# Attention scores as eight 32x64 array tiles side by side in four shared PSUM banks, with the maximum added row-tiled, in a straight program, and x normalised on GpSimd

## The diff under test

Scores and shifted scores of a whole unit now share four PSUM banks, `ps_w`, where there were two pairs. A product has 128 moving columns, and eight of them, four row groups by two column halves, are issued one after another; row group g writes to bank g. The maximum is added by four products with 32 rows of contraction, each into its own bank, and `halves` is built for that on GpSimd. Per step the order on TensorE is: scores of unit j; output heads of j - 3; weighted values of j - 2; transposes of j + 3; output projection of j - 3; gate of j + 2; transpose of the maxima of j; shifted scores of j - 1; transposes of the weighted sums of j - 2; value, query and key projections of j + 2. The loops are gone: each engine's program is written out for all steps. GpSimd normalises x, which ScalarE did. The order of the heads in the query and key weights is adapted to the new layout.

```diff
+                for part in range(2):
+                    for g in range(GROUPS):
+                        rows = halves[32 * g:32 * (g + 1), part, :]
+                        pool.wait_ge(halves_chain, 1 + 2 * part)
+                        nc.gpsimd.affine_select(out=rows, in_=rows, compare_op=ALU.is_ge, fill=0.0, base=2 * SEQ * part,
+                                                pattern=[[1, P]], channel_multiplier=-SEQ)
+                    nc.gpsimd.drain().then_inc(halves_chain, 1)
+                    for g in range(GROUPS):
+                        rows = halves[32 * g:32 * (g + 1), part, :]
+                        pool.wait_ge(halves_chain, 2 + 2 * part)
+                        nc.gpsimd.affine_select(out=rows, in_=rows, compare_op=ALU.is_ge, fill=0.0, base=SEQ - 1 - 2 * SEQ * part,
+                                                pattern=[[-1, P]], channel_multiplier=SEQ)
+                    nc.gpsimd.drain().then_inc(halves_chain, 1)
...
-        shift = sb("shift", [P, 2, UNIT_TILES, 2, 512], F32R)
-        prob_t = sb("prob_t", [P, UNIT_TILES, 2, PER_TILE, SETS, SEQ])
+        shift = sb("shift", [P, 2, 512], F32R)
+        prob_t = sb("prob_t", [P, GROUPS, UNIT_TILES, PER_TILE, 2, SEQ])
...
-        ps_s = psum("ps_s", 2)
-        ps_st = psum("ps_st", 2)
+        ps_w = psum("ps_w", GROUPS)
...
+                def by_head(i, left, right, first, last):
+
+                    s = i % UNROLL
+                    for m in range(SEQS):
+                        at = slice(m * SEQ, (m + 1) * SEQ)
+                        for h2 in range(2):
+                            for g in range(GROUPS):
+                                rows = slice(32 * g, 32 * (g + 1))
+                                done = nc.tensor.matmul(ps_w[h2 * SEQ:(h2 + 1) * SEQ, g * 512 + m * P:g * 512 + (m + 1) * P],
+                                                        qk_t[rows, s, left, at], qk_sets[rows, s, h2:SETS:2, right, at],
+                                                        start=first, stop=last or m == SEQS - 1)
+                    return done
+
+                def step(j):
+                    i = j
+                    if on(i):
+                        wait(pe, qk_landed[i % UNROLL], landed(i, UNROLL, SETS))
+                        wait(pe, exp_done, 2 * (i - 1))
+                        by_head(i, 0, 1, True, True).then_inc(scores_done, 1)
+                    i = j - 3
+                    if on(i):
+                        wait(pe, heads_ready, i + 1)
+                        wait(pe, turned_taken, upto(j + 3))
+                        for k in range(UNIT_TILES):
+                            last = nc.tensor.transpose(ps_turn[:, k * P:(k + 1) * P], heads_out[:, i % 2, k, :], t.ident[:, :])
+                        last.then_inc(heads_t_done, 1)
+                    i = j - 2
...
+                    i = j - 2
+                    if on(i):
+                        wait(pe, exp_done, 2 * (i + 1))
+                        wait(pe, av_taken, i)
+                        wait(pe, v_taken, i + 1)
+                        for m in range(SEQS):
...
+                                        prob_t[:, hp // 2, k, b, hp % 2, :], start=True, stop=True)
+                        last.then_inc(pv_done, 1)
...
+                    i = j + 3
+                    if on(i):
+                        wait(pe, normed_ready, i + 1)
+                        wait(pe, turned_taken, i)
+                        wait(pe, out_t_ready, j - 2)
+                        wait(pe, top_split, j)
                         if gated:
...
+                    i = j
+                    if on(i):
+                        wait(pe, top_ready, 2 * (i + 1))
+                        nc.tensor.transpose(ps_turn[0:32, 0:P], top[:, i % 2, :, :].rearrange("p h a -> p (h a)"),
+                                            t.ident[:, :]).then_inc(top_turned, 1)
+                    i = j - 1
+                    if on(i):
+                        wait(pe, shift_landed[i % 2], landed(i, 2, 4))
+                        wait(pe, top_ready, 2 * upto(j + 1))
+                        for g in range(GROUPS):
+                            rows = slice(32 * g, 32 * (g + 1))
+                            nc.tensor.matmul(ps_w[:, g * 512:(g + 1) * 512], t.halves[rows, :], shift[rows, i % 2, :], start=True, stop=False)
+                        by_head(i, 1, 0, False, False).then_inc(shifted_done, 1)
+                    i = j - 2
...
+                        last.then_inc(v_done, 1)
+                        wait(pe, heads_ready, j - 1)
+                        wait(pe, qk_taken, i)
...
+                for j in range(-5, N + 4):
+                    step(j)
...
-                    i, s = j + 3, (u + 3) % UNROLL
-                    if on(i):
-                        wait(act, offset_ready, i + 1)
-                        wait(act, in_t_done, i - 1)
-                        for k in range(UNIT_TILES):
-                            last = nc.scalar.activation(normed[:, s % 2, 0, k, :], t.x[:, span(i * UNIT_TILES + k, P)], ACT.Identity,
-                                                        scale=rstd[:, s, 0, k:k + 1], bias=offset[:, s, 0, k:k + 1])
-                        last.then_inc(x_normed, 1)
-                    i, s = j + 1, (u + 1) % UNROLL
...
+                    i = j - 1
+                    if on(i):
+                        wait(act, shifted_done, i + 1)
+                        wait(act, pv_done, i)
+                        for half in range(2):
+                            nc.scalar.activation(prob_t[:, 2 * half:2 * half + 2, :, :, :, :].rearrange("p g k b m q -> p (g k b m q)"),
+                                                 ps_w[:, half * 1024:(half + 1) * 1024], ACT.Exp).then_inc(exp_done, 1)
...
+                        for n in range(NORMS):
+                            for k in range(UNIT_TILES):
+                                src = ctx_in[:, s, k, :] if n else t.x[:, span(i * UNIT_TILES + k, P)]
+                                last = nc.gpsimd.tensor_scalar(normed[:, i % 2, n, k, :], src, rstd[:, s, n, k:k + 1],
+                                                               offset[:, s, n, k:k + 1], ALU.mult, ALU.add)
+                        last.then_inc(normed_ready, 1)
...
-                def maximum(i, s, k):
-                    wait(dve, scores_done, 2 * i + k + 1)
-                    wait(dve, top_turned, i - 1)
-                    nc.vector.tensor_reduce(out=top[:, s % 2, k, :], in_=ps_s[:, :].rearrange("p (a q) -> p a q", q=SEQ),
-                                            op=ALU.max, axis=AX.X).then_inc(top_ready, 1)
...
+                        wait(dve, scores_done, i + 1)
+                        wait(dve, top_turned, i - 1)
+                        for half in range(2):
+                            nc.vector.tensor_reduce(out=top[:, i % 2, half, :],
+                                                    in_=ps_w[:, half * 1024:(half + 1) * 1024].rearrange("p (a q) -> p a q", q=SEQ),
+                                                    op=ALU.max, axis=AX.X).then_inc(top_ready, 1)
```

More of the change, by code:

```diff
@@ L191, in prepare @@
         cols = sb("cols", [P, 11])
-        halves = sb("halves_raw", [P, P])
+        halves = sb("halves_raw", [P, 2, P])
         rows = sb("rows", [P, 2, P])
@@ L268, in _ @@
                 nc.gpsimd.memset(t.zero[:, :], 0.0)
+                nc.gpsimd.memset(halves[:, :, :], 1.0).then_inc(halves_chain, 1)
                 pool.wait_ge(zeros_ready, 1)
@@ L322, in _ @@
                 s = float(HEAD_DIM) ** -0.5
[L324 to L329, removed]
                 for g in range(11):
@@ L354, in _ @@
                 nc.vector.tensor_copy(t.qk_bias[:, 1, 1:2], cols[:, 8:9]).then_inc(chain, 1)
-                dve.wait_ge(chain, 4)
+                dve.wait_ge(chain, 2)
                 nc.vector.tensor_scalar(t.qk_bias[:, 0, 0:1], sums[:, 1:2], s, None, ALU.mult)
                 nc.vector.tensor_copy(vb_wide[:, :, :], vb[:, :].unsqueeze(2).to_broadcast([P, 2, P])).then_inc(value_bias_ready, 1)
+                dve.wait_ge(halves_chain, 5)
+                nc.vector.tensor_tensor(t.halves[:, :], halves[:, 0, :], halves[:, 1, :], ALU.add)
                 dve.wait_ge(hi_taken, 12)
@@ L380, in attention, with on, upto, landed @@
     N = T // UNIT_TILES
-    steps = Steps(N, lead=4, lag=5, unroll=UNROLL)
-    on = steps.on
     wq, wk, wv, wo = (t.wa[:, layer, n, :] for n in range(4))
     NORMS = 2 if gated else 1
+    SEQS = UNIT_TILES * PER_TILE
+    def on(i):
+        return 0 <= i < N
+    def upto(count):
+        return min(count, N)
+    def landed(i, slots, copies):
+        return 16 * copies * (i // slots + 1)
     with ExitStack() as ctx:
@@ L490, in _ @@
             def _(pe):
[L491 to L512, removed]
@@ new lines, in step @@
+                    if on(j) or on(j + 2):
+                        wait(pe, turned_taken, upto(j + 4))
+                        wait(pe, out_t_ready, j - 2)
```

(172 more changed lines are left out.)

290 lines of the change are left out of this document (66 added, 224 removed).

## The computation

```python
x = x + xattn0(layernorm(x), ctx)   # layer norms of query, context and result, sigmoid gate
x = x + ffn0(layernorm(x))          # 128 -> 512 (silu gate) -> 512 -> 512 -> 128
x = x + xattn1(layernorm(x), ctx)
x = x + ffn1(layernorm(x))          # 128 -> 512 (relu) -> 128

# inside an attention, for each sequence of 64 queries and 64 keys
scores = einsum('bqhd,bkhd->bhqk', q, k) / sqrt(8)
attn = softmax(scores, axis=-1)
out = einsum('bhqk,bkhd->bqhd', attn, v) @ Wo + bo
```

## Where the time went without the edit

| | before |
|---|---|
| time, median of three runs | 1246.75 us |
| profiled execution: its own time / its span | 1249.84 us / 1248.0 us |
| TensorE busy | 1147.7 us (92%) |
| VectorE busy | 713.6 us (57%) |
| ScalarE busy | 795.6 us (64%) |
| GpSimd busy | 258.4 us (21%) |
| mean granted TensorE clock, share of full speed | 0.957 |

### One profiled run, no edit

How to read it: one execution, slowest core, us unless ns; L and a number is a source line. 1 busy time by engine, 2 the same in 40 slices (tenths; PEclk the granted TensorE clock), 3 DMA queues, 4 the chain that set the end, 5 groups by cost and what they waited for, 6 DMA issues and landing times. The chain is left out here.

```text
span 1248.0 us, 34741 instructions
## 1 busy us (share of the span) xinstructions
PE 1147.7 (92%) x12859; PEld 804.4 (64%) x12859; DVE 713.6 (57%) x1898; ACT 795.6 (64%) x1475; POOL 258.4 (21%) x512
## 2 busy tenths in 40 slices
PE   3499999999998499999999998499999999997998
PEld 2256666666665377888887876256666666656886
DVE  3346666666655557676666754144444444436995
ACT  2255556665554488888888886165555555546886
POOL 2643333333320100000000000522111112101110
PEclk9599999999999599999999999599999999998999
DMA  8311111111110000000000000111111111100111
GB/s 225 96 43 44 44 43 41 39 39 41 38 31 6 2 1 1 0 0 0 0 0 0 0 0 1 35 52 44 48 42 41 45 46 43 45 14 1 42 37 57
DMA packets 56370, 41.35 MB, mean 33 GB/s; under 512 B 19857, under 2 KB 45201, under 8 KB 56273
## 3 DMA queue, kind: packets, MB, share of 16 engines
q1 hardware_dynamic: 54048, 39.62, 10.5%
q0 software_dynamic: 352, 0.27, 0.3%
q10 hardware_dynamic: 1872, 0.14, 0.1%
HBM read 16.93 MB, written 4.19 MB: 17 GB/s over the span
## 5 line engine op out<-in xcount | busy, mean ns | idle before, releaser
L629 ACT ACTIVATE prob_t<-ps_st 128x1024 f32<-128x1024 f32 x128 | 131.0, 1023 | 144.1 <-PE ps_st L510 144.1
L928 PE MATMUL g_ps<-g_h_lo,w_hi 128*128 128x512 f32 x512 | 206.7, 404 | 0.0
L929 PE MATMUL g_ps<-g_h_hi,w_hi 128*128 128x512 f32 x512 | 202.3, 395 | 0.0
L776 DVE TENSOR_REDUCE top<-ps_s 128x16 f32<-128x1024 f32 x128 | 156.7, 1225 | 54.6 <-PE ps_s L497 46.0
L1144 DVE TENSOR_TENSOR g_h_lo<-g_h,g_h_hi 128x512 fp32r<-128x512 f32 x192 | 132.5, 690 | 92.3 <-ACT g_h_hi L1092 88.3
L497 PE MATMUL ps_s<-qk_sets,qk_t 32*64 32x256 f32 x2048 | 143.5, 395 | 4.4 <-DVE top L776 3.0
L510 PE MATMUL ps_st<-qk_sets,qk_t 32*64 32x256 f32 x2048 | 139.8, 387 | 0.0
L1092 ACT ACTIVATE g_h_hi<-g_h 128x512 fp32r<-128x512 f32 x192 | 121.3, 632 | 18.5 <-DVE g_h L1154 14.5
L130 POOL TENSOR_TENSOR front_rstd<-front_spread,minus_half 128x4 f32<-128x4 f32 x32 | 33.3, 1041 | 404.6 <-DVE front_spread L123 404.6
L928 PEld LDWEIGHTS g_ps<-g_h_lo,w_hi 128*128 128x128 f32 x512 | 97.1, 190 | 22.8
L929 PEld LDWEIGHTS g_ps<-g_h_hi,w_hi 128*128 128x128 f32 x512 | 97.1, 190 | 20.9
(11 more groups left out here) (179 smaller groups left out, 2120.4 us busy)
## 6 DMA issues: line engine op xcount, KB each, us to landing
qk_sets<-qk_t SPq DMA_DIRECT2D x256, 64.0 KB, 1.9
ctx_in<-in_ctx SPq DMA_DIRECT2D x32, 128.0 KB, 2.4
ctx_in<-in_ctx_t SPq DMA_DIRECT2D x32, 128.0 KB, 2.3
out_x<-x_res SPq DMA_DIRECT2D x16, 256.0 KB, 2.3
raw_mid<-in_L_ffn_h_w SPq DMA_DIRECT2D x2, 1024.0 KB, 16.0
shift<-minus_top_hi SPq DMA_DIRECT2D x128, 8.0 KB, 1.9
shift<-minus_top_lo SPq DMA_DIRECT2D x128, 8.0 KB, 1.9
x_res<-in_x SPq DMA_DIRECT2D x2, 512.0 KB, 8.7
```

Source lines behind the costliest of these rows:

```text
L629: nc.scalar.activation(prob_t[:, k, :, :, :, :].rearrange("p h b m q -> p (h b m q)"), ps_st[:, :], ACT.Exp).then_inc(exp_done, 1)
L776: nc.vector.tensor_reduce(out=top[:, s % 2, k, :], in_=ps_s[:, :].rearrange("p (a q) -> p a q", q=SEQ), op=ALU.max, axis=AX.X).then_inc(to ...
L928: nc.tensor.matmul(out, w_hi, x_lo, start=first and w_lo is None, stop=False)
L929: return nc.tensor.matmul(out, w_hi, x_hi, start=False, stop=last)
```

## Measured

Run time went down by 4.6%.

The kernel after the change takes 1190.37 us, the median of four runs (1185.69 to 1194.20); the kernel before took 1247.09 us in four runs beside it. The ratio is 0.9542, with a 95% interval of 0.9518 to 0.9566. The profiled execution has a span of 1190.0 us.

A forecast was written before the change was run, and what follows sets the result against it. The prediction took TensorE to bound both attentions; savings of 32 x 1.2 us in layer 1 and 32 x 1.1 us in layer 0, 74 us, less a few us given back, led to 1175 us, between 1110 and 1240.

The forecast's parts named there:

- TensorE bounds both attentions: Both attentions: TensorE is the limit, at 10.0 us a unit in layer 1 and about 11.1 us in layer 0.
- 35 us forecast for that layer: Layer 0 attention: 32 units each save 1.1 us, from about 11.1 us to 10.0 us.
- Eight tiles at the pace of the narrow products: Scores and shifted scores: 64 instructions at 20.5 ns take 1.3 us, saving 0.9 us in each of two passes.
- 0.8 us saved on the addition: Adding the maximum, 1.45 us a unit before: four row tiles save perhaps 0.8 us.
- a ring of 8.4 us: Shared banks: scores, maxima, turned maxima, addition with shifted scores, exponentials and four handovers form a closed chain of 8.4 us.
- layer 1 comes to 8.8 us: Layer 1 attention: a unit takes 8.8 us, as not all other TensorE work fits beside maxima and exponentials.
- The ring's term for addition and shifted scores: Shared banks' closed chain in a unit: adding the maximum and the shifted scores together take 1.7 us.
- 38 us had been forecast: Layer 1 attention: 32 units each save 1.2 us.
- VectorE's fixed order holds layer 0 at 10.0 us: Layer 0 attention: VectorE, busy some 7 us a unit in one fixed order, keeps a unit at 10.0 us.
- moving x off ScalarE gives nothing: Normalising x on GpSimd instead of ScalarE saves no time, since ScalarE has idle time.
- The longer run-in: Start of the attentions: a longer run-in and building the halves on GpSimd together give back a few us.
- The way to the slower side: Scores passes: 64-column tiles every 43 ns, 2.75 us a pass, time near 1310 us; slower by over 0.5% had chance 0.15.

## Review

### Why the direction was right, and where the size went

The main cause of the 57 us (1247.09 to 1190.37 us) is the packing of the array: eight tiles of 32x64 in flight where there were four. A pass over the scores of a unit (two 128-row tiles) fell from 2 x 1.02 us before to 1.14 us, and there are two such passes in a unit, scores and shifted scores. With four tiles of 256 columns put back alone, the kernel took 1256.08 us, so the packing carries 66 us, more than the whole gain. The rest of the change together costs about 9 us: with four tiles put back, layer 0 took 28 us longer from its first unit's maxima to its last's than in the kernel before, and the run-outs, from a layer's last maxima to its feed-forward, were 18 us shorter together. The packing alone in the kernel before was not run. The Trainium skill says of the array in "TensorEngine Tiling (Array Packing)", Key Properties: different tiles can load weights and multiply in parallel. This trace agrees: 64 instructions, each recorded at 278 ns on average, started within 1.14 us.

**TensorE bounds both attentions.** Right for the kernel before: it was busy 177.35 of 180 us in layer 0 and 168.28 of 170 us in layer 1. After the change the two passes are on the chain that sets the unit of layer 1: with the packing undone each grew by 0.74 us, and the unit by 1.53 us. The length of a unit of layer 0 was overestimated: it was 10.7 us and not 11.1 us, so 13 of the 35 us forecast for that layer were not there to be saved.

**Eight tiles at the pace of the narrow products, 20.5 ns each, and 0.8 us saved on the addition.** Right, and a little too careful: the 64 instructions came every 18 ns, and the four row-tiled additions of the maximum took 0.44 us where two blocks of two had taken 2 x 0.64 us, 0.84 us less.

**The shared banks close a ring of 8.4 us, and layer 1 comes to 8.8 us.** The ring exists, but it closes elsewhere, and 8.8 us was 0.7 us too long. From one pass of scores to the next it was 1.25 us to the maxima, 2.36 us of maxima, 0.34 us to the addition, 0.44 us of addition, 1.14 us of shifted scores, 0.69 us of transposes and hand-over, 0.87 us of division and 1.06 us of projections: 8.15 us, and that was the unit. The exponentials, 2.05 us in the forecast ring, ended at 904.95 us, before the next scores at 905.53 us, and were not in it. The ring's term for addition and shifted scores, 1.7 us, was less than its own parts (0.65 and 1.3 us); they took 1.58 us. Of TensorE's other work about 2.3 us stood beside the maxima (906.67 to 908.96 us), the rest between the shifted scores and the next scores. Layer 1 gave 51 us where 38 us had been forecast: 41 us from its first unit's maxima to its last's, and 10 us in the run-out.

**VectorE's fixed order holds layer 0 at 10.0 us, and moving x off ScalarE gives nothing.** This step failed. The cause was GpSimd. Its step on unit j took the small operations on the moments of unit j + 5 first, and VectorE delivers those moments late in its own step; only then did it normalise unit j + 4, which the next transposes need. So the chain closed through both engines: 2.45 us from the transposes of the normalised tiles to the shifted scores, 1.13 us of shifted scores, 0.70 us to VectorE's division, 2.35 us of VectorE until GpSimd has the moments, and 3.86 us of GpSimd until the next transposes, together 10.49 us, the unit. With both inputs normalised there, TensorE waited 1.68 us in each unit. With GpSimd's two blocks swapped and nothing else changed a unit took 8.74 us and the kernel 1129.95 us, so VectorE's order could not have held 10 us. With x alone given back to ScalarE a unit took 9.65 us and the kernel 1165.61 us: the part of the change that the prediction called worth nothing cost 25 us. Idle time on ScalarE says that taking work off it gains nothing; it says nothing of what the work costs where it goes.

**Clock.** The prediction counted no loss by TensorE's clock. In layer 0 four units took about 12.9 us and two about 11.75 us in place of 10.5 us. From the timeline and the busy time by stretch around one of them:

```profile
138.37 1.10 PE L541 MATMUL ps_av<-prob_t,v_by_pair 128*32 128x64 f32 x64
141.16 1.03 PE L556 MATMUL ps_turn<-ident,normed 128*128 128x128 f32 x4 [1.68 <-POOL normed L730]
```

```profile
core 0: us, PE busy (x) PEld busy (x) DVE busy (x) ACT busy (x) POOL busy (x), PEclk, DMA share, GB/s
136.00:140.00 4.00, 3.47 (x134) 2.59 (x133) 3.38 (x14) 2.79 (x8) 2.42 (x7) 1.00 0.04 10
140.00:144.00 4.00, 2.84 (x13) 2.54 (x13) 1.97 (x4) 0.73 (x2) 2.46 (x5) 0.66 0.20 66
144.00:148.00 4.00, 4.00 (x77) 2.85 (x78) 0.93 (x4) 1.51 (x4) 0.00 (x0) 0.50 0.14 44
148.00:152.00 4.00, 3.85 (x134) 2.99 (x136) 3.34 (x16) 2.88 (x7) 1.56 (x4) 0.99 0.01 1
```

The granted clock was at the upper level (2.4 GHz) before the wait, stood at 0.50, the lower one (1.2 GHz), from 144 to 148 us, and came back. The mean granted clock was 0.73 or 0.74 in each of the four units, 0.85 in each of the two, and 1.00 in the units of 10.5 us. The six longer units lost 1.27, 2.45, 2.51, 2.36, 1.25 and 2.49 us, 12.3 us together. With GpSimd's two blocks swapped, the wait was gone, the granted clock was 1.00 from 70 to 345 us, and layer 0 took 270.6 us from its first unit's maxima to its last's in place of 324.4 us. So the wait and the clock together kept the steady part of layer 0 from gaining anything; the 9.7 us that the layer brought came from its run-out.

**The sum.** 38 us and 35 us were forecast, 51 us and 10 us came. The run-out was no term of the sum. It gave 21 us (10.9 us in layer 0, about 10 us in layer 1), of which 18 us stayed with four tiles put back: in the new order the shifted scores follow one unit behind the scores, where they followed two behind. The longer run-in, put at a few us together with the building of the halves, showed as 0.4 us before the first maxima of layer 0 and 1.0 us before those of layer 1. From maxima to maxima the 73 us of the forecast were 41 us in layer 1 and none in layer 0. That the total of 1175 us missed by only 15 us is in part luck: the run-out filled a good part of what layer 0 did not give. The way to the slower side, 64-column tiles at 43 ns each, did not occur: they came every 18 ns.

### What to carry to other kernels

Small products that fill half of the array's tiles are worth packing when TensorE is the bound: the gain can be estimated from the pace of narrow tiles that the trace already has. When work moves to an engine that idles most of the time, follow that engine's own fixed order first: an engine busy 26% of the span, and 43% of a stretch of this stage (76.69 of 180 us), held the stage, because an operation that waits for late data stood ahead of one whose data had long been there. And the latest input of a step should be consumed last in the step, which here was worth 60 us with no work removed. In a pipeline over units, a stage that follows one unit sooner also shortens the run-out of every layer, here by about 10 us each.

### What the runs showed of the hardware that was not expected

The instructions of products that go round eight tiles start every 18 ns (64 in 1.14 us), and those of four column tiles every 16 ns (64 in 1.04 us, in the kernel with GpSimd's two blocks swapped), while one of them is recorded at 221 to 278 ns. Four tiles of 32x64 with 256 columns start every 59 ns (32 in 1.88 us). A repeated idle time of 1.7 us in a unit of 10.5 us was followed by a halved clock in six units and not in the others; with the wait gone the mean granted clock from 60 to 240 us rose from 0.92 to 0.99, and from 70 to 345 us it was 1.00. What picks the units was not tried.

TensorE also stood still for 0.7 to 1.3 us at full clock in some units, with nothing in the profile that it waited for, in the kernel after the change and in that with GpSimd's blocks swapped. In the steady parts of the kernel before with its loops written out, and of the changed kernel with four tiles put back, no such stop was over 0.4 us, so a straight program alone does not bring it. Its cause stays open.
